# The film row products in four column groups, summed by the turn

## What was changed

The four chunks of a film row product no longer add up in 4 rows of PSUM. Each goes to rows of its own, 32 apart, through its own group of 32 columns: `cond_s` holds each chunk's 4 condition columns padded with zeros to 32. All 128 rows are copied to SBUF. The turn is now a product with `pick`, a 128 x 4 matrix with a one wherever the row is congruent to the column modulo 32, so that it sums the four chunks while it turns. `pick` is a reduction of the identity. The clearing of `cond_s` and this reduction run on VectorE at the start.

```diff
--- before.py
+++ after.py
@@ -175,6 +175,7 @@
         cols_mm, cols_set = sem("cols_mm"), sem("cols_set")
         hid_rows, perm_set, bias_mm, bias_set = sem("hid_rows"), sem("perm_set"), sem("bias_mm"), sem("bias_set")
         cond_set, film_mm, film_set = sem("cond_set"), sem("film_mm"), sem("film_set")
+        pick_set = sem("pick_set")
         w_hi_set, w_lo_set, stack_set = sem("w_hi_set"), sem("w_lo_set"), sem("stack_set")
 
 
@@ -230,10 +231,11 @@
         wraw_late = sb("wraw_late", [P, 5, KC, D], F32, late)
         embw = sb("embw", [P, 2, EC, 2 * D], F32, late)
         brow_late = sb("brow_late", [1, 3, D], F32, late)
-        emb_rows = sb("emb_rows", [B, 2, 2 * D], F32, late)
+        emb_rows = sb("emb_rows", [P, 2, 2 * D], F32, late)
         cond_t = sb("cond_t", [P, B * EC], F32, late)
         cond_h = sb("cond_h", [P, B * EC], F32, late)
-        cond_s = sb("cond_s", [P, B * EC], F32, late)
+        cond_s = sb("cond_s", [P, EC, M_HEAD], F32, late)
+        pick = sb("pick", [P, B], F32, late)
         emb_e = sb("emb_e", [P, 2, 2, KC, B], F32, late)
         emb_p = sb("emb_p", [P, 2, KC, B], F32, late)
         emb_q = sb("emb_q", [P, 2, KC, B], F32, late)
@@ -929,7 +931,7 @@
                     weight_lo(n)
                 elif name == "film_rows":
                     dve.wait_ge(film_mm, n + 1)
-                    dve.tensor_copy(emb_rows[:, n, :], w_now[0:B, :]).then_inc(film_set, 1)
+                    dve.tensor_copy(emb_rows[:, n, :], w_now[:, :]).then_inc(film_set, 1)
                 elif name == "film_turn":
 
                     dve.wait_ge(film_mm, 3)
@@ -1067,7 +1069,13 @@
             dve.wait_ge(cond_set, 1)
             dve.tensor_scalar(cond_h[:, :], cols[:, CD:CD + B * EC], 0.5, None, ALU.mult).then_inc(cond_set, 1)
             dve.wait_ge(cond_set, 2)
-            dve.scalar_tensor_tensor(cond_s[:, :], cond_t[:, :], 1.0, cond_h[:, :], ALU.add, ALU.mult)\
+            dve.memset(cond_s[:, :, :], 0.0).then_inc(pick_set, 1)
+            dve.tensor_reduce(pick[:, :], ident[:, :].rearrange("p (k b) -> p b k", k=EC)[:, 0:B, :], AX.X, ALU.add)\
+               .then_inc(pick_set, 1)
+            dve.wait_ge(pick_set, 1)
+            dve.scalar_tensor_tensor(cond_s[:, :, 0:B].rearrange("p k b -> p b k"),
+                                     cond_t[:, :].rearrange("p (b k) -> p b k", k=EC), 1.0,
+                                     cond_h[:, :].rearrange("p (b k) -> p b k", k=EC), ALU.add, ALU.mult)\
                .then_inc(cond_set, 1)
             for h in range(LEAD):
                 for t in range(TT):
@@ -1224,8 +1232,8 @@
                     pe.wait_ge(cond_set, 3)
                     pe.wait_ge(emb_in, 32)
                     for c in range(EC):
-                        ins = pe.matmul(w_now[0:B, :], cond_s[:, :].rearrange("p (b k) -> p k b", k=EC)[:, c, :],
-                                        embw[:, n, c, :], start=(c == 0), stop=(c == EC - 1))
+                        ins = pe.matmul(w_now[M_HEAD * c:M_HEAD * c + M_HEAD, :], cond_s[:, c, :],
+                                        embw[:, n, c, :], start=True, stop=True)
                     ins.then_inc(film_mm, 1)
                     free[bank] = (film_set, n + 1)
                 elif name == "film_turn":
@@ -1233,7 +1241,8 @@
                     for l in range(2):
                         for f in range(2 * KC):
                             o = (2 * KC * l + f) * B
-                            ins = pe.transpose(w_now[:, o:o + B], emb_rows[:, l, P * f:P * f + P], ident[0:B, 0:B])
+                            ins = pe.matmul(w_now[:, o:o + B], emb_rows[:, l, P * f:P * f + P], pick[:, :],
+                                            start=True, stop=True)
                     ins.then_inc(film_mm, 1)
                     free[bank] = (film_set, 3)
                 elif name == "bias_rows":
```

## The computation

```python
def _L0_cond_ref(x, emb, ...):                 # emb is cond_2048, 4 x 512
    xn = layer_norm(x, norm_w, norm_b)
    ...                                        # q, k, v, softmax attention over 16 heads -> y
    e = jax.nn.silu(emb) @ emb_w + emb_b       # 4 x 512 times 512 x 512
    scale, shift = jnp.split(e[:, None, :], 2, axis=2)
    h = layer_norm(y, sb_norm_w, sb_norm_b) * (1.0 + scale) + shift
    h = jax.nn.silu(h) @ out_w + out_b
    return x + h
# _L1_cond_ref: the same film step with its own emb_w and emb_b, after a linear attention
x = _L0_cond_ref(x, cond_2048, ...)
x = _L1_cond_ref(x, cond_2048, ...)
```

## The kernel as it stood

| what | before |
|---|---|
| time, median of 3 runs (lowest to highest) | 488.67 us (488.58 to 492.45) |
| the profiled execution: its own time / its span in the trace | 488.71 us / 487.0 us |
| TensorE busy | 410.8 us (84%) |
| VectorE busy | 342.7 us (70%) |
| ScalarE busy | 265.0 us (54%) |
| GpSimd busy | 97.4 us (20%) |
| chain that ended last: TensorE / VectorE / ScalarE / issue | 65% / 16% / 10% / 5% |
| granted TensorE clock, mean | 0.905 |

### Its profile

One profiled execution on the slowest core, in us unless ns is written; L12 is line 12 of the kernel. 1 busy time (PEld: TensorE's weight loads), 2 busy tenths in 40 slices (PEclk: granted clock), 3 DMA queues, 4 the chain that ended last, 5 costly groups with the idle time before them and its releaser, 6 DMA issues.

```text
span 487.0 us, 6375 instructions
## 1 busy us (share of the span) xinstructions
PE 410.8 (84%) x2033; PEld 245.6 (50%) x2033; DVE 342.7 (70%) x784; ACT 265.0 (54%) x494; POOL 97.4 (20%) x220
## 2 busy tenths in 40 slices
PE   3858989998998999969889999699889986755844
PEld 0523736343455666626547667356446652344634
DVE  5588778577787887757869777667776741376663
ACT  2400667454668757565595676565845777321502
POOL 6982100000034300022162100221421003011000
PEclk9865899999999999969989999889989997957976
DMA  7642300312140023021600040205000000300001
GB/s 221 239 134 83 132 2 1 114 66 88 58 140 2 1 72 107 4 86 44 197 2 2 25 152 3 89 3 175 23 0 3 1 3 1 108 0 0 1 1 43
DMA packets 22330, 29.56 MB, mean 61 GB/s; under 512 B 3405, under 2 KB 12437, under 8 KB 22297
## 3 DMA queue, kind: packets, MB, share of 16 engines
q1 hardware_dynamic: 21030, 28.11, 17.8%
q10 hardware_dynamic: 1074, 1.05, 0.7%
q0 software_dynamic: 192, 0.01, 0.0%
HBM read 9.75 MB, written 2.10 MB: 24 GB/s over the span
## 4 chain that ended last, share of the span: by engine, by line
PE 65%; DVE 16%; ACT 10%; issue 5%; POOL 3%; DMA 1%; ACTq 0%; DVEq 0%
PE w_ps L1102 16%; PE m_ps L1259 13%; PE y_ps L1287 11%; PE s_ps L1271 9%; DVE negmax L1019 5%; PE w_ps L1124 4%; DVE stats_last L754 2%; PE m_ps L1102 2%; ACT probs L694 2%; ACT zn L666 1%; PE w_ps L1227 1%; ACT k_sb L634 1%; PE w_ps L1219 1%; ACT x_in L666 1%; PE w_ps L1212 1%
## 5 line engine op out<-in xcount | busy, mean ns | idle before, releaser
L1019 DVE TENSOR_REDUCE negmax<-m_ps 128x1 f32<-128x512 f32 x256 | 170.3, 684 | 72.0 <-PE m_ps L1259 71.0
L694 ACT ACTIVATE probs<-s_ps 128x512 f32<-128x512 f32 x256 | 147.5, 598 | 119.0 <-PE s_ps L1271 118.4
L1259 PE MATMUL m_ps<-k_stack,q_stack 96*128 96x512 f32 x256 | 124.6, 496 | 13.9 <-DVE negmax L1019 10.6
L1271 PE MATMUL s_ps<-q_stack,k_stack 98*128 98x512 f32 x256 | 106.0, 419 | 3.3 <-ACT probs L694 3.3
L1259 PEld LDWEIGHTS m_ps<-k_stack,q_stack 96*128 96x128 f32 x256 | 51.9, 203 | 90.6 <-DVE negmax L1019 63.5
L1287 PE MATMUL y_ps<-probs,v_aug 128*32 128x512 f32 x512 | 73.2, 640 | 0.0
L1271 PEld LDWEIGHTS s_ps<-q_stack,k_stack 98*128 98x128 f32 x256 | 50.0, 197 | 16.1 <-ACT probs L694 9.2
L464 POOL TENSOR_TENSOR newton_last<-rstd_last 128x4 f32<-128x4 f32 x27 | 5.3, 198 | 244.5 <-DVE rstd_last L770 243.1
L1124 PE MATMUL w_ps<-ident,zn 128*128 128x128 f32 x88 | 21.4, 357 | 22.3 <-DVE zn L839 12.0
L1124 PEld LDWEIGHTS w_ps<-ident,zn 128*128 128x128 f32 x88 | 13.4, 170 | 30.3 <-issue 23.3
L1102 PE MATMUL w_ps<-w_hi,at_hi 128*128 128x256 f32 (+1 forms) x78 | 25.1, 335 | 2.5 <-ACT at_hi L639 2.5
(11 more groups left out here) (254 smaller groups left out, 655.4 us busy)
## 6 DMA issues: line engine op xcount, KB each, us to landing
q_stack<-qk_hi SPq DMA_DIRECT2D x32, 128.0 KB
q_stack<-qk_lo SPq DMA_DIRECT2D x32, 128.0 KB
k_stack<-qk_hi SPq DMA_DIRECT2D x32, 128.0 KB
k_stack<-qk_lo SPq DMA_DIRECT2D x32, 128.0 KB
x_res<-in_x SPq DMA_DIRECT2D x4, 512.0 KB, 3.7
out<-x_res SPq DMA_DIRECT2D x4, 512.0 KB, 3.0
x_in<-in_x SPq DMA_DIRECT2D x3, 512.0 KB, 3.7
embw<-in_L_cond_emb_w SPq DMA_DIRECT2D x1, 1024.0 KB, 8.3
```

What stands on the lines that cost most here:

```text
L694: act.activation(probs[:, k % 2, j, :], s_ps[j % 2][:, :], ACT.Exp).then_inc(S["exp"], 1)
L1019: dve.tensor_reduce(negmax[:, g % 2, TT * j + t:TT * j + t + 1], m_ps[M_BANK[TT * h + t]][:, :], AX.X, ALU.max, negate=True).then_inc(S["m ...
L1259: pe.matmul(m_ps[M_BANK[TT * h + t]][:, :], qs[g][0:ROWS_SCORE, j, P * t:P * t + P], ks[g][0:ROWS_SCORE, j, :], start=True, stop=True).the ...
L1271: pe.matmul(s_ps[j % 2][:, :], ks[g][0:ROWS_SHIFTED, j, P * c:P * c + P], qs[g][0:ROWS_SHIFTED, j, :], start=True, stop=True).then_inc(S[" ...
```

## On the chip

Run time went down by 0.51%.

| what | before | after |
|---|---|---|
| median (lowest to highest) | 490.22 us, 20 runs (488.58 to 492.89) | 487.57 us, 20 runs (485.27 to 491.93) |
| ratio after / before, 95% interval | | 0.9949 (0.9929 to 0.9969) |
| the profiled execution: time / span | 488.71 us / 487.0 us | 486.24 us / 484.5 us |
| TensorE busy / VectorE busy | 410.8 / 342.7 us | 409.9 / 342.0 us |
| granted TensorE clock, mean | 0.905 | 0.901 |

The changed kernel is 2.65 us faster by the medians (490.22 - 487.57), half a per cent. Runs of one kernel differ by more than that (before by 4.3 us, after by 6.7 us), so the interval and the traces have to carry the reading, not single times.

What follows compares the result with a forecast made beforehand. It took TensorE to set the pace at batch 0's film row products, with VectorE's chain on the path at the start. 5.1 - 0.4 - 0.6 - 1.2 = 2.9 us less gave 485.8 us, range 484.0 to 488.2.

Steps and rivals of the forecast that it cites:

- The film products: 5.1 us less: Batch 0, two film row products: side by side each costs about 1.0 us, 5.1 us less on the path.
- 0.4 us taken off for TensorE waiting for maxima: Behind the faster film products: TensorE waits for maxima that come sooner behind the copies, 0.4 us off the gain.
- The turn: 0.6 us more: Turn of the film rows: a full matrix product of twice as many passes, counted 0.6 us more.
- 0.3 us for the memset and the reduction: Start, VectorE's chain ahead of the first maxima: the added memset and reduction by themselves cost about 0.3 us.
- 0.9 us for a memset held behind GpSimd: Start: GpSimd's clearing may hold the new VectorE memset by about 1.8 us; half a chance, so 0.9 us.

## Review

### Why the prediction was right, and which of its terms were off

The main cause of the outcome is that the four chunks of a film row product run side by side in four groups of 32 columns. Each of the two products takes 0.99 us on TensorE instead of 3.53 us, in a stretch where TensorE sets the pace (busy for 30.3 of the 32 us from 88 to 120, in both kernels). Putting the chunks back into one column group, with the padding to 32 columns and the product form of the turn kept, made each product 3.55 us and the kernel 5.8 us slower (492.34 against 486.52 us). The two products save 5.1 us. What takes half of that away again is a dearer turn of the film rows into columns (1.1 us), the memset and the reduction that the change adds to the start (0.3 us on the chain there), and the lower TensorE clock in places where the kernel before had a higher one in its profiled execution (0.9 to 1.1 us are traced).

This ledger compares the two profiled executions by the start of the same operation. A score product is the one that a VectorE maximum reads. First, the rows of the kernel before that it starts from, from its chain of waits:

```profile
99.20 0.43 PE m_ps L1259
...
112.98 0.43 PE m_ps L1259
...
113.63 0.99 PE y_ps L1287 x8
```

| operation | before | after | shift | what lies between |
|---|---|---|---|---|
| first film product | 89.81 us | 90.33 us | +0.52 us | start of the kernel |
| score product behind the second one | 99.20 us | 94.66 us | -4.54 us | film products: -5.06 us |
| turn | 112.39 us | 107.82 us | -4.57 us | nothing |
| score product behind the turn | 112.98 us | 109.50 us | -3.48 us | turn: +1.09 us |
| end of the span | 487.0 us | 484.5 us | -2.5 us | +1.0 us |

- **The film products: 5.1 us less, read from the product of the probabilities with v.** Right: 5.06 us. The price came from a neighbour in the same kernel with the same number of columns and passes in the same four groups. The Trainium skill, *TensorEngine Tiling (Array Packing)*, Performance Considerations, When to Use Tiling, gives 4x column tiling for a left free dimension of 32, as here; this trace shows 3.53 / 0.99 = 3.6 times.
- **0.4 us taken off for TensorE waiting for maxima.** Not there: between the first film product and the work behind the second, the changed kernel is faster by 5.06 us, all of what the two products save. VectorE still idled 0.31 to 0.41 us ahead of the three maxima around the two products, so TensorE did not wait for it there.
- **The turn: 0.6 us more.** Mis-sized: 1.09 us at the score product behind it, 1.02 us at the product of the probabilities after that (its lead is 113.63 - 110.08 = 3.55 us). Doubling the passes was right, but a pass of the product costs more than a transpose: 1.68 us / 16 = 0.105 us against 0.58 / 8 = 0.072 us. Contracting 32 rows in place of 128 did not make it cheaper (1.87 us). Why a pass of the product is dearer stays open. With eight transposes in its place the turn took 0.58 us and the work behind was 1.0 us sooner; the time of that kernel, 486.9 us in 4 runs, does not show it, and in its profiled execution the lead went where the clock was low (from 4.00 us at 117 us to 1.35 us at 149 us).
- **The start: 0.3 us for the memset and the reduction, and 0.9 us for a memset held behind GpSimd.** The first half is right: with the pair moved to an earlier wait of VectorE, 0.26 us of the chain were freed, and the lag of the first maximum is still there, within 0.02 us, at 52 us. The step that failed is the second, the held memset at half of 1.8 us. The new memset ran in 0.17 us beside GpSimd's memset and was not held, while the scaling of 16 columns was held for 1.78 us again. The rule that such a VectorE instruction is not held is in the Trainium skill, *SBUF — State Buffer*, Who interferes with whom: an instruction with at most one SBUF input outside the two-port modes (which also take the ports shared with GpSimd) does not contend with GpSimd, and `tensor_scalar` is among those that can enter these modes and then contend. The trace agrees for both. The forecast had given the memset half a chance to behave like the scaling.
- **The clock was left out of the sum.** It cost about what was charged for the held memset. At 52 us the changed kernel lags by 0.32 us, at a clock of 0.50, which is 0.16 us of work at the full clock. From 52 to 56 us, with TensorE busy throughout, its mean clock was 0.77 against 0.87, which is 0.40 us of work. Together that is 0.56 us, near the 0.52 us at the first film product. If the clock rises later because the work comes later, the clock's own part is only 0.2 us. A further part was lost at the clock of 0.77 from 137 to 141 us. By the starts of the same products of the probabilities the changed kernel led by 3.55 us at 110 us, still by 3.54 us at 135.04 us (against 138.58 us), and by 2.88 us at 147.91 us (against 150.79 us): 0.67 us. With the memset and the reduction moved earlier, the profiled execution had the full clock in both stretches; it led by 4.14 us at 109.49 us, by 4.12 us at 146.67 us, and ended 4.0 us ahead. The rest of the loss, from the lead of 2.88 us to the 2.5 us at the end, is not traced.

So the total, 2.9 us forecast and 2.65 us measured, is close by luck as well as by reading: 1.3 us too much was charged for the held memset and the waits, 0.5 us too little for the turn, and nothing for the clock (0.9 to 1.1 us traced). Without the first two errors the sum would have been 2.9 + 1.3 - 0.5 = 3.7 us. The lower clock and what is not traced took it down to the 2.5 us between the two profiled executions. The time itself, 485.8 us, came out 1.8 us too low against 487.57 us, for the most part because the three runs it was counted from had a median of 488.67 us where twenty had 490.22 us.

Whether the change itself makes the clock fall between 137 and 141 us stays open. Both profiled executions of the changed kernel have that fall (0.77 and 0.82), that of the kernel before and that with the pair moved have not (1.00 and 1.00). The changed kernel's executions have mean clocks of 0.892 to 0.904, those of the kernel before 0.895 to 0.909, and no run here separates the change from the draw.

### What to carry to other kernels

A product with few stationary columns (the rows of its output) and a contraction in several chunks can give each chunk its own column group, if something behind it can do the sum; a kernel that already packs the array shows the price in its own rows. The sum that moves into a turn makes it a full product, with more passes that are dearer each, so take the price of a pass from a row of the same kind, and not only the number of passes. For a change of half a per cent, compare the start of the same operation in both traces, and read the granted clock of each stretch before a shift is put down to the code. Take the base of a forecast from many runs: here the median of three lay 1.55 us under that of twenty, more than half of the gain.

### What the runs showed of the hardware

- In fp32, four column groups finished eight passes over 512 columns in 0.99 us, one group in 3.55 us; 4 or 32 stationary columns made no difference (3.53 and 3.55 us).
- A product pass of 4 columns took 0.105 us with weights of 128 x 128, and no less with 32 x 128 (1.87 us for sixteen). A transpose of 4 x 128 took 0.072 us (0.58 us for eight).
- Beside a GpSimd memset, a VectorE memset of 128 x 128 took 0.17 us, and a reduction of 128 x 16 took 0.11 us, while a VectorE `tensor_scalar` of 128 x 16 took 1.78 us and ended when GpSimd's memset did.
- The granted clock rose and fell at other places from one execution to the next: from 52 to 56 us, where TensorE was busy throughout, its mean was 0.94, 0.87, 0.77, 0.72, 0.67 and 0.58 in the six profiled executions of this case. Against the kernel before (0.87), the execution at 0.94 gained 0.38 us between 52 us and the first film product, and that at 0.58 lost 0.99 us.
